# Masked local attention inside an FFN block: the mask added by VectorE instead of TensorE, the maximum subtracted by GpSimd

## The diff under test

The two matmuls that wrote the mask into PSUM ahead of the scores are gone; the first score matmul of each bank starts the accumulation group. VectorE adds the mask to the scores on their way from PSUM to `rot[b]`, and takes the maximum from there. GpSimd subtracts the maximum, in place, in a new step `shift`, one in each of the four steps of a turn, behind the addition and `clip`. TensorE increments a semaphore, `turns_seen`, that nothing waits for.

```diff
             def scores(n, b):
                 pe.wait_ge(qk_evicted, n.cur(b))
 
-                for h2 in range(2):
-                    nc.tensor.matmul(pair(b)[:, h2, :].rearrange("p (j n) -> p j n", j=PAIRS), m.ident_b[:, :],
-                                     m.mask[:, bass.ds(n.later, 1), :].broadcast_to([P, PAIRS, P]),
-                                     start=True, stop=False, skip_group_check=True)
+                pe.sem_inc(turns_seen, 1)
...
-                                start=False, stop=True, skip_group_check=True)
+                                start=j == 0, stop=True, skip_group_check=True)
                 last.then_inc(s_ready, 1)
...
             def maximum(n, b):
                 dve.wait_ge(s_ready, n.cur(b))
-                nc.vector.tensor_reduce(neg_max[:, b, :].rearrange("p (j a) -> p a j", a=2),
-                                        pair(b).rearrange("p a (j n) -> p a j n", j=PAIRS),
-                                        AX.X, ALU.max, negate=True).then_inc(max_ready, 1)
-                dve.wait_ge(max_ready, n.cur(b))
                 nc.vector.tensor_tensor(rot[b][:, :].rearrange("p (j a n) -> p a j n", j=PAIRS, a=2),
                                         pair(b).rearrange("p a (j n) -> p a j n", j=PAIRS),
-                                        neg_max[:, b, :].rearrange("p (j a) -> p a j", a=2).unsqueeze(3).broadcast_to([P, 2, PAIRS, P]),
-                                        ALU.add).then_inc(shift_ready, 1)
+                                        m.mask[:, bass.ds(n.later, 1), :].unsqueeze(2).broadcast_to([P, 2, PAIRS, P]),
+                                        ALU.add).then_inc(mask_done, 1)
+                dve.wait_ge(mask_done, n.cur(b))
+                dve.wait_ge(shift_ready, n.prev(b))
+                nc.vector.tensor_reduce(neg_max[:, b, :], rot[b][:, :].rearrange("p (h n) -> p h n", h=FH),
+                                        AX.X, ALU.max, negate=True).then_inc(max_ready, 1)
...
+            def shift(n, b):
+                pool.wait_ge(max_ready, n.cur(b))
+                s = rot[b][:, :].rearrange("p (h n) -> p h n", h=FH)
+                nc.gpsimd.tensor_tensor(s, s, neg_max[:, b, :].unsqueeze(2).broadcast_to([P, FH, P]),
+                                        ALU.add).then_inc(shift_ready, 1)
+
             def turn(n, f, x):
                 if n:
                     normalise(n, 2)
                     add(n, 3)
                     clip(n, 3)
+                if n:
+                    shift(n, 1)
 
                 if n:
                     normalise(n, 3)
                 if x:
                     add(x, 0)
                     clip(x, 0)
+                if n:
+                    shift(n, 2)
 
                 if x:
                     normalise(x, 0)
                     add(x, 1)
                     clip(x, 1)
+                if n:
+                    shift(n, 3)
 
                 if x:
                     normalise(x, 1)
                     add(x, 2)
                     clip(x, 2)
+                if x:
+                    shift(x, 0)
```

More of the change, by code:

```diff
@@ L402, in ffn_phase @@
         u = sb("u", [HC, CH, B * P])
-        zeroed, x1_zero, x1_before, sums_seen = (sem(s) for s in ("zeroed", "x1_zero", "x1_before", "sums_seen"))
+        zeroed, x1_zero, x1_before, sums_seen, turns_seen = (
+            sem(s) for s in ("zeroed", "x1_zero", "x1_before", "sums_seen", "turns_seen"))
         ht_staged = [sem(f"ht_staged{i}") for i in range(2)]
@@ L410, in ffn_phase @@
                  "rot_done", "add_done", "k_ready", "tr_ready", "qk_evicted", "v_evicted", "s_ready",
-                 "max_ready", "shift_ready", "p_ready", "pt_ready", "pt_evicted", "pv_ready", "rd_ready",
+                 "mask_done", "max_ready", "shift_ready", "p_ready", "pt_ready", "pt_evicted", "pv_ready", "rd_ready",
                  "o_ready", "ot_ready", "ot_evicted")
@@ L414, in ffn_phase @@
          rot_done, add_done, k_ready, tr_ready, qk_evicted, v_evicted, s_ready,
-         max_ready, shift_ready, p_ready, pt_ready, pt_evicted, pv_ready, rd_ready,
+         mask_done, max_ready, shift_ready, p_ready, pt_ready, pt_evicted, pv_ready, rd_ready,
          o_ready, ot_ready, ot_evicted) = [sem(s) for s in per_b]
@@ L810, in _ @@
         def _(dve):
-            for s in (ss_ready, rot_done, max_ready, shift_ready, rd_ready, o_ready):
+            for s in (ss_ready, rot_done, mask_done, max_ready, rd_ready, o_ready):
                 dve.sem_inc(s, B)
@@ L943, in _ @@
         def _(pool):
-            for s in (add_done, ssc_ready, k_ready):
+            for s in (add_done, ssc_ready, k_ready, shift_ready):
                 pool.sem_inc(s, B)
```

## The computation

```python
q = l2norm(q) * qs; k = l2norm(k) * ksc
q, k = rotary_xpos(q, k)
sim = jnp.einsum('bhwid,bhwjd->bhwij', bq, bk)          # 64 queries, 128 keys
mask = (i < j) | (i > j + WINDOW) | (j == -1)
sim = jnp.where(mask, -jnp.finfo(sim.dtype).max, sim)
attn = jax.nn.softmax(sim, axis=-1)
out = jnp.einsum('bhwij,bhwjd->bhwid', attn, bv)
x = x + o @ wo                                          # then LN, two matmuls with a GELU gate, w2
```

## Where the time went without the edit

| | |
|---|---|
| time, median of 3 | 2437.93 us (2436.02 to 2438.91) |
| the profiled execution | 2444.11 us, span 2441.1 us |
| busy, whole span | TensorE 2267.7, VectorE 1802.2, ScalarE 1502.4, GpSimd 769.5 us |
| busy in 120 to 860 us (first FFN phase, 740 us) | TensorE 706.1, VectorE 510.8, ScalarE 458.6, GpSimd 282.9 us |
| busy in 1680 to 2400 us (second FFN phase, 720 us) | TensorE 691.4, VectorE 512.4, ScalarE 452.0, GpSimd 282.7 us |
| granted TensorE clock in the two stretches | 0.99 and 1.00 |

### Its profile

One profiled execution on the slowest core, in us unless ns is written; L12 is line 12 of the kernel. 1 busy time (PEld: TensorE's weight loads), 2 busy tenths in 40 slices (PEclk: granted clock), 3 DMA queues, 4 the chain that ended last, 5 costly groups with the idle time before them and its releaser, 6 DMA issues. The chain is left out here.

```text
span 2441.1 us, 49236 instructions
## 1 busy us (share of the span) xinstructions
PE 2267.7 (93%) x17324; PEld 1078.4 (44%) x17324; DVE 1802.2 (74%) x2550; ACT 1502.4 (62%) x1989; POOL 769.5 (32%) x692
## 2 busy tenths in 40 slices
PE   3899999999998879999999999997999999999996
PEld 2455555555555312222222222223555555555553
DVE  3677677677775489989989899925767777777773
ACT  2466666666665416767767677775666666666663
POOL 2534333343442350212112113004434434433430
PEclk9999999999999869999999999998999999999998
DMA  5221111111110160211211111002111111111111
GB/s 128 50 45 41 40 40 41 42 40 41 41 42 19 47 147 5 54 30 36 51 30 39 48 30 44 14 1 47 38 45 42 39 43 41 41 40 41 41 31 35
DMA packets 156681, 104.53 MB, mean 43 GB/s; under 512 B 105255, under 2 KB 132177, under 8 KB 154257
## 3 DMA queue, kind: packets, MB, share of 16 engines
q1 hardware_dynamic: 122000, 72.32, 12.6%
q0 software_dynamic: 32656, 29.30, 5.3%
q10 hardware_dynamic: 1904, 1.31, 0.2%
HBM read 34.68 MB, written 8.65 MB: 18 GB/s over the span
## 5 line engine op out<-in xcount | busy, mean ns | idle before, releaser
L1474 DVE TENSOR_REDUCE att_neg_half<-psum 128x1 f32<-128x512 f32 x1024 | 655.2, 685 | 32.2 <-PE psum L1375 30.1
L1449 ACT ACTIVATE att_probs<-psum 128x1024 f32<-128x1024 f32 x512 | 496.0, 1021 | 246.0 <-PE psum L1398 244.3
L956 POOL TENSOR_TENSOR f_rot<-f_rot 128x1024 f32<-128x1024 f32 x128 | 302.2, 2361 | 556.3 <-DVE f_rot L834 556.3
L829 DVE TENSOR_TENSOR f_rot<-psum,tab 128x1024 f32<-128x1024 f32 x128 | 156.8, 1225 | 270.9 <-ACT f_sq L676 201.1
L968 POOL TENSOR_TENSOR f_rot<-f_rot,f_rnorm 128x1024 f32<-128x1024 f32 x128 | 243.6, 1903 | 283.8 <-ACT f_rnorm L693 283.8
L1398 PE MATMUL psum<-Q,K 96*128 96x512 bf16 x1024 | 272.8, 389 | 11.3 <-issue 10.7
L492 PE MATMUL psum<-wqkv,f_hT 128*128 128x512 f32 (+1 forms) x512 | 252.1, 616 | 33.0 <-DMA f_hT<-xs 16.5
L1409 PE MATMUL psum<-att_probs,att_vq 128*9 128x512 f32 x2048 | 271.9, 603 | 0.6 <-ACT att_probs L1449 0.6
L1375 PE MATMUL psum<-Km,Qm 32*128 32x512 bf16 x704 | 167.4, 409 | 15.0 <-DVE psum L1506 13.1
L706 ACT ACTIVATE f_rot<-f_rot 128x1024 f32<-128x1024 f32 x128 | 135.3, 1057 | 70.5 <-DVE f_rot L849 69.8
L834 DVE TENSOR_TENSOR f_rot<-psum,tab 128x512 f32<-128x512 f32 x256 | 163.7, 681 | 0.0
(11 more groups left out here) (149 smaller groups left out, 3723.6 us busy)
## 6 DMA issues: line engine op xcount, KB each, us to landing
f_v_mix<-f_v_cur SPq DMA_DIRECT2D x256, 130.0 KB, 2.2
f_qkT<-f_qkT SPq DMA_DIRECT2D x128, 128.0 KB, 2.3
Q<-qk_parts POOLq DMA_DIRECT2D x16, 576.0 KB, 2.3
K<-qk_parts POOLq DMA_DIRECT2D x48, 192.0 KB, 8.7
f_hT<-xs SPq DMA_DIRECT2D x128, 64.0 KB, 2.1
qk_parts<-prj_parts SPq DMA_DIRECT2D x16, 256.0 KB, 4.7
Qm<-qk_parts POOLq DMA_DIRECT2D x40, 64.0 KB, 2.2
Km<-qk_parts POOLq DMA_DIRECT2D x80, 32.0 KB, 2.4
```

The lines of the kernel that those rows point to most:

```text
L829: nc.vector.tensor_tensor(rot[b][:, :].rearrange("p (q h d) -> p q h d", q=2, h=FH), qk, one, ALU.mult)
L956: nc.gpsimd.tensor_tensor(rot[b][:, :], rot[b][:, :], rot2[b % 2][:, :], ALU.add).then_inc(add_done, 1)
L1449: nc.scalar.activation(probs[u % 2][:, 2 * e:2 * e + 2, :], e_slot(e), ACT.Exp, scale=float(DH) ** -0.5).then_inc(e_done, 1)
L1474: last = nc.vector.tensor_reduce(neg_half[:, q.slot(ahead), row, kc:kc + 1], bank[:, :], AX.X, ALU.max, negate=True)
```

## A guess before measuring

The prediction took the ScalarE and VectorE loop as the bound, TensorE just behind. Per tile, 7.0 us less 0.3 us, times 32 tiles, gave 214 us; added to 2438 us, 2652 us, range 2590 to 2690 us.

## Timing with the edit

New time over old: 1.0926, so slower.

The changed kernel takes 2663.22 us (2661.71 to 2665.78, 4 runs) against 2438.09 us (2436.02 to 2438.91, 4 runs) before. The ratio is 1.0926, with a 95% interval of 1.0907 to 1.0945: 225 us slower, inside the predicted range and 11 us above the predicted 2652 us.

A forecast was written before the change was run, and what follows sets the result against it.

The forecast's parts named there:

- the loop: ScalarE's exponential and square with VectorE's passes, hardly any slack: taken as the bound, growing by 2.0 us a batch row.
- GpSimd's pass: GpSimd's subtraction between maximum and exponential: 1.90 us, from its normalisation's form, plus about 0.1 us for the extra hop.
- three of four steps of a tile: Steps of a tile said to have no slack: each grows by 2.0 us.
- the one whose exponential waited for a table load: Fourth step of a tile, its table load ending 1.03 us behind the shift's end: grows by 1.0 us.
- 0.3 us a tile back: Perhaps 0.3 us a tile regained because TensorE's outputs end earlier without the mask matmuls.
- The rival: VectorE and ScalarE gaps only mirror TensorE, 95% busy: about 68 us come off, for 2370 us; chance of faster 0.04.
- The predicted cost of a tile: Growth of a tile's four steps, 7.0 us less 0.3 us: 6.7 us, over 32 tiles 214 us.

## Review

### Why the prediction was right, and where its sizes were off

**What bounds the kernel.** The prediction took the loop exponential, squares (ScalarE), rotation, sums, division and the two passes over the scores (VectorE) as the bound, although TensorE was busy 93% of the span and VectorE only 74%. The runs bear it out. With GpSimd's pass left out of the changed kernel, and the mask matmuls still gone, it took 2413.43 us; with the pass in, 2663.22 us. So the pass costs 250 us, or 1.95 us for each of its 128 calls, and one call takes 1.90 us. (That the two agree so closely is in part chance: the regular tiles pay 1.71 us a call in the first layer and 1.85 us in the second, and the rest lies in first and last tiles and in longer steps.) This is the main cause of the result: the subtraction became a third pass in series between scores and exponential, because the mask addition had taken its place on VectorE.

**That the length of the loop is what counts.** With the same GpSimd pass run at the same place on a spare tile, and the exponential not waiting for it, the kernel took 2419.18 us, as without the pass. With half the pass on the path (1.04 us) it took 2534.65 us, although the crossing to GpSimd was the same. So neither GpSimd's load nor the crossing to a third engine costs anything to speak of; the two hops, VectorE to GpSimd and GpSimd to ScalarE, measure 0.08 and 0.03 us.

**The steps.** The prediction added 2.0 us to three of four steps of a tile and 1.0 us to the one whose exponential waited for a table load. Measured in the second layer of a phase: 1.93, 1.96 and 1.77 us, and 0.95 us. In the first layer one of the three, said to have no slack, grew by 1.14 us only, as it had slack that was not read. A tile gives 6.1 to 6.6 us instead of the predicted 6.7.

**What the mask matmuls were worth.** The prediction gave 0.3 us a tile back, 10 us in all. With the pass left out, and as many VectorE passes as before, the removal gave 27 us (ratio to before 0.989), 0.8 us a tile. The larger part, missed by the prediction, is in the step with the table load: the load stands without a gap behind a GELU that waits for TensorE, so 0.45 us came off there. The other 0.3 us came off where VectorE's division waits for TensorE's output matmuls, as predicted. With the pass in place that gain is partly hidden again: the mask matmuls put back on TensorE added only 11 to 16 us. The rival, that TensorE, 95% busy in the first FFN stretch, was the bound, asked for 68 us off the kernel's time. The Trainium skill, page "Perfetto Trace Analysis", section "Identifying the Most-Contended Engine", says that the share of time in matmuls is not a good measure of how near TensorE is to its limit. This trace agrees: taking up to 68 us of matmuls off an engine that was 93% busy brought 27 us.

**What was not foreseen.** The predicted cost of a tile was too high, and yet the time was 11 us above the forecast: 214 us were predicted, and the regular tiles explain some 183 us, by the starts of the exponentials in the traces. That the total came so near is therefore in part luck. Two terms that the prediction left out made up for the difference. The first tile of each phase grew by about 10 us, not 6.7: all its steps take the pass in full, and most of them ran at a granted clock of 0.85 or 0.86.

And TensorE, which now waits for the exponential, was granted a lower clock in places. In seven steps it fell on matmuls that stand ahead of the outputs for which VectorE's division waits (six times the same eight, which took 4.64 to 5.30 us instead of 3.60, behind a wait of 1.9 us), and these steps were 1.3 to 1.6 us longer than others of their kind. With the longer steps in the last tile of each phase (1.2 to 2.8 us each) it makes about 17 us in all. Where the clock fell on matmuls that end in a wait for the exponential anyway, the step kept its length. The granted clock from 120 to 900 us was 0.98, against 1.00 from 120 to 790 us in the kernel before. The Trainium skill says in "TensorE: Matmul & The Clock Gate", Part 1, that the clock has two levels, 1.2 and 2.4 GHz, and follows how busy the engine has been recently. This trace agrees in that falls came behind waits of 1.75 and 1.89 us; another wait of 1.75 us passed without one, so the last wait alone does not decide it.

**GpSimd's pass.** Its 1.90 us came from a row of the same form, and it measured 1.90. The Trainium skill, "GPSIMD Engine Reference", section "Performance versus the Vector engine", gives 1.96 as GpSimd's time over VectorE's for an addition of two tensors of 2048 float32 a partition. Here, over 1024 a partition and with the second operand broadcast, it is less: 1.90 to 1.22 us, or 1.56, against the subtraction of the kernel before, which read PSUM, and 1.90 to 1.32 us, or 1.44, against the same in-place pass on VectorE. Put on VectorE, that pass made the kernel 2592.02 us: 71 us less than on GpSimd, and still 6% over the kernel before.

### What to carry to other kernels

When the busiest engine is at 93%, look at whether the others form a closed loop: if an exponential starts 0.04 us behind a pass, and that pass's engine then idles 2.28 us while the exponential and the square (2.01 us from the start of one to the end of the other) run, a pass added between them is paid in full wherever the step has no other slack, whatever the idle share of the engine that does it. Moving an operation from a matmul to an evicting pass is free only if the evicting pass had to be made anyway; here it displaced the subtraction, which then needed a pass of its own. A quick check of such a reading is to leave the disputed pass out and to run it off the path.

### What the runs showed of the hardware that I had not expected

- TensorE's granted clock fell to its lower level for a few microseconds behind waits of 1.75 and 1.89 us: at one place in some tiles, at another in others with the same work, and in some not at all. It cost 1.3 to 1.6 us where the slowed matmuls were waited for (eight took 5.30 instead of 3.60 us), and nothing where they ended in a wait anyway (four took 3.60 instead of 1.95 us). What decides the place was not found.
- A GpSimd pass over 128x1024 with a broadcast operand takes 1.90 us and over 128x512 1.04 us, so nearly all of it goes with the size: about 0.2 us is fixed (twice 1.04 less 1.90).
- The in-place subtraction took VectorE 1.32 us from SBUF, against 1.22 us for the one that read PSUM. Why was not tried.
